# Sorting row numbers by expert instead of rows, in a graph-attention and mixture-of-experts kernel

### What does this kernel compute?

```python
# x: (6250, 256); src, dst: 200000 edges, sorted by dst
x = x + gnn(layernorm(x), src, dst)      # attention over edges, 8 heads of 32
xt = layernorm(x)                         # (6250, 256)
probs = softmax(xt @ Wr + br)             # 8 experts
top_p, top_idx = top_k(probs, 2)
weights = top_p / top_p.sum(-1)
xn = layernorm(xt)
for e in range(8):                        # per expert, needed for its own tokens only
    y[e] = gelu((xn * ln_g[e] + ln_b[e]) @ W1[e] + b1[e]) @ W2[e] + b2[e]
x = x + sum(weights[k] * y[top_idx[k]] for k in range(2))
```

### What does the change do?

The scatters of rows are gone. VectorE turns a token's place into a cell (expert and window of 128 places) and a column, makes one-hot matrices of both, and TensorE's product of the two, over the chunk's 2 x 625 choices, is a list of row numbers for each expert. SyncE stores the lists behind each expert's earlier ones, and stores the normalized rows once, in token order. In the expert stage SyncE loads the row numbers of a group, GpSimd gathers its rows by them, and the result of a group is scattered one group later, after the next gather. List entries that are no token point to spare rows, so the filling of each expert's end is gone too.

```diff
-            def scatters(c):
-                pool.wait_ge(slot_ready, 2 * (c + 1))
-                pool.wait_ge(xn_ready, c + 1)
-                for u in range(C):
-                    for k in range(2):
-                        nc.gpsimd.indirect_dma_start(
-                            xg, bass.IndirectOffsetOnAxis(ap=slot[b][:, 2 * u + k:2 * u + k + 1], axis=0),
-                            xn[:, u, k, :], None).then_inc(sent, 16)
...
+            def list_of(c):
+                pe.wait_ge(cells_ready, 2 * (c + 1))
+                for j in range(2 * C):
+                    mm = nc.tensor.matmul(list_bank, by_cell[:, j, :], by_column[:, j, :],
+                                          start=(j == 0), stop=(j == 2 * C - 1))
+                mm.then_inc(listed, 1)
...
+                step(nc.vector.tensor_tensor(
+                    by_cell[:], m["iota"][0:NP, 0:NX * WINDOWS].unsqueeze(1).to_broadcast(cells),
+                    cell[:].rearrange("p u k -> p (u k)").unsqueeze(2).to_broadcast(cells), ALU.is_equal))
+                nc.vector.tensor_tensor(
+                    by_column[:], m["iota"][0:NP, :].unsqueeze(1).to_broadcast(columns),
+                    column[:].rearrange("p u k -> p (u k)").unsqueeze(2).to_broadcast(columns), ALU.is_equal
+                    ).then_inc(cells_ready, 1)
...
+            def write_lists(c):
+                dve.wait_ge(listed, c + 1)
...
+            def send_lists(c):
+                sp.wait_ge(list_ready, c + 1)
+                if c:
+                    sp.wait_ge(list_sent, 16 * NX * c)
+                _, firsts = nc.values_load_multi_w_load_instructions(
+                    list_first[b][0:1, 0:NX], engines=[sp.engine], min_val=0, max_val=NX * CAP - LIST)
+                for e in range(NX):
+                    sp.dma_start(order[:, bass.ds(firsts[e], LIST)].rearrange("k (a b) -> a k b", b=P),
+                                 lists[b][e * WINDOWS:(e + 1) * WINDOWS]).then_inc(list_sent, 16)
...
+                    sp.dma_start(chunk(normed, c)[part], xn[b][part]).then_inc(xn_stored, 16)
...
-                    sp.dma_start(xrow[:, h, :], xg[bass.ds(rows[h], P), :]).then_inc(row_loaded[h], 16)
+                sp.dma_start(comes_from[:], of_group[0]).then_inc(comes_loaded, 16)
+                sp.wait_ge(goes_taken, taken)
+                sp.dma_start(goes_next[:], of_group[1]).then_inc(goes_loaded, 16)
...
+            def gather(n):
+                    pool.wait_ge(comes_loaded, index)
+                    pool.wait_ge(row_used[h], used)
+                    nc.gpsimd.indirect_dma_start(
+                        xrow[:, h, :], None, normed, bass.IndirectOffsetOnAxis(ap=comes_from[:, h:h + 1], axis=0)
+                        ).then_inc(row_loaded[h], 16)
...
+                with pool.Fori(first, end) as g:
+                    gather(pool.snap(g + 1))
+                    scatter(g)
...
+            gather(0)
             load(1)
             with pool.Fori(0, NX - 2) as e:
                 load(e + 2)
-                scatters(e)
+                groups(e)
```

More of the change, by code:

```diff
@@ L75 @@
 PARAMS = 2 * KD + JH + D
-FILL = TOK
-XROW = D + 1
+WINDOWS = -(-(C * NP + TOK) // P)
+LIST = WINDOWS * P
+assert (CHUNKS - 1) * C * NP + LIST <= CAP and NX * WINDOWS <= P
 def tile(t, n=NP):
@@ L97, in gnn_ffn @@
     skip_rows = nc.dram_tensor("skip_rows", (N, D), F32).ap()
-    xg = nc.dram_tensor("tokens_by_expert", (NX * CAP, XROW), F32).ap()
-    y2 = nc.dram_tensor("results_by_token", (2 * N + P, D), F32).ap()
+    normed = nc.dram_tensor("normed_rows", (N, D), F32).ap()
+    order = nc.dram_tensor("order_by_expert", (2, NX * CAP), I32).ap()
+    y2 = nc.dram_tensor("results_by_token", (2 * N + TOK, D), F32).ap()
     with ExitStack() as ctx:
@@ L139, in gnn_ffn @@
                      expert_inputs=(W1, W2, ln_g, ln_b, b1, b2))
-            edge_route_phase(nc, m, bank, table, x, skip_rows, xg)
-        expert_phase(nc, m, bank, xg, y2, ln_g, ln_b, W1, b1, W2, b2)
+            edge_route_phase(nc, m, bank, table, x, skip_rows, normed, order)
+        expert_phase(nc, m, bank, normed, order, y2, ln_g, ln_b, W1, b1, W2, b2)
         combine_phase(nc, m, y2, out)
@@ L656, in weight_loads, with edge_route_phase @@
             (params[:, B2:B2 + D], b2.to_broadcast([P, D])))
-def edge_route_phase(nc, m, bank, table, x, skip_rows, xg):
+def edge_route_phase(nc, m, bank, table, x, skip_rows, normed, order):
     with ExitStack() as ctx:
@@ L697, in edge_route_phase @@
         xlt = sb("xlt", [P, C * KD, NP])
-        xn = sb("r_xn", [NP, C, 2, XROW])
+        xn = [sb(f"r_xn{b}", [NP, C, D]) for b in range(2)]
         logits, top8, pick8 = sb("logits", [NP, C, NX]), sb("top8", [NP, C, 8]), sb("pick8", [NP, C, 8], U32)
@@ L703, in edge_route_phase @@
         place, junk = sb("place", [NP, C, 2]), sb("junk", [NP, C, 2, NX])
-        slot = [sb(f"slot{b}", [NP, C * 2], I32) for b in range(2)]
-        padding = sb("padding", [P, FILL // P, XROW])
+        window, column, cell = sb("window", [NP, C, 2], I32), sb("column", [NP, C, 2]), sb("cell", [NP, C, 2])
+        by_cell, by_column = sb("by_cell", [NP, 2 * C, NX * WINDOWS]), sb("by_column", [NP, 2 * C, P])
+        lists = [sb(f"lists{b}", [NX * WINDOWS, 2, P], I32) for b in range(2)]
+        list_first = [sb(f"list_first{b}", [1, NX], I32) for b in range(2)]
+        shifted, unused = sb("shifted", [NX * WINDOWS, P], I32), sb("unused", [NX * WINDOWS, P])
+        spare_row, odd, spare_from = sb("spare_row", [NX * WINDOWS, P]), sb("odd", [P, 1], I32), sb("spare_from", [P, 1])
         crow, cwhole = sb("count_row", [1, 6, NX]), sb("count_whole", [1, NX], I32)
@@ L716, in edge_route_phase @@
         rank_bank = bank[4][0:NP, LOGITS + C * NX:LOGITS + 2 * C * NX].rearrange("p (u e) -> p u e", e=NX)
-        assert LOW + HIGH == C * KD and LOGITS + 2 * C * NX <= 512 and LOW // 2 * NP <= 512
+        BASE = LOGITS + 2 * C * NX
+        list_bank = bank[4][0:NX * WINDOWS, SIDE:SIDE + P]
+        assert LOW + HIGH == C * KD and BASE + NX <= 512 and LOW // 2 * NP <= 512 and P <= HIGH * NP
         gathered = sems("gathered", ROWBUF)
@@ L727, in edge_route_phase @@
             "peak_dve", "peak_pe", "windows_moved", "forgotten", "resumed"))
-        skin_loaded, xin_loaded, sent = (sem(s) for s in ("skin_loaded", "xin_loaded", "sent"))
+        skin_loaded, xin_loaded, list_sent, xn_stored = (sem(s) for s in ("skin_loaded", "xin_loaded", "list_sent", "xn_stored"))
         consts, skin_used, x_used, x_added, ex_ready, r_ready, aggregated, std1_ready, var2_ready, std2_ready = (
@@ L731, in edge_route_phase @@
                              "std1_ready", "var2_ready", "std2_ready"))
-        xl_ready, xlt_psum, xlt_ready, logit_psum, mask_ready, ranked, slot_ready, xn_first, xn_ready = (sem(s) for s in (
-            "xl_ready", "xlt_psum", "xlt_ready", "logit_psum", "mask_ready", "ranked", "slot_ready", "xn_first", "r_xn_ready"))
+        xl_ready, xlt_psum, xlt_ready, logit_psum, mask_ready, ranked, cells_ready, listed, list_ready, xn_ready = (
+            sem(s) for s in ("xl_ready", "xlt_psum", "xlt_ready", "logit_psum", "mask_ready", "ranked", "cells_ready",
+                             "listed", "list_ready", "r_xn_ready"))
         route_step, end_step, weight_exp = sem("route_step"), sem("end_step"), sem("weight_exp")
-        counted, count_ready, filled = sem("counted"), sem("count_ready"), sem("filled")
+        counted, count_ready = sem("counted"), sem("count_ready")
         begun = m["begun"]
@@ L814, in _ @@
                 rounds.up_to(c, body)
[L815 to L819, removed]
         @block.tensor
@@ L881, in ranks_of @@
                                  mask[b][:, 1:1 + C, :].rearrange("p u e -> p (u e)"), start=True, stop=False)
[L882 to L886, removed]
+                for v in range(1, C):
+                    nc.tensor.matmul(rank_bank[:, v:C, :], ones16[:],
+                                     mask[b][:, v, :].unsqueeze(1).to_broadcast([NP, C - v, NX]),
+                                     start=False, stop=(v == C - 1))
+                nc.tensor.matmul(bank[4][0:1, BASE:BASE + NX], ones16[:, 0:1], mask[b][:, 0, :], start=True, stop=True
+                                 ).then_inc(ranked, 1)
+            def list_of(c):
[4 more added lines that the diff above has]
+                mm.then_inc(listed, 1)
             for k in range(BUF):
@@ L916, in _ @@
                     ranks_of(c - 1)
+                    list_of(c - 1)
+                    pe.wait_ge(list_ready, c)
                 logits_of(c)
             ranks_of(CHUNKS - 1)
-            pe.wait_ge(slot_ready, 2 * CHUNKS)
+            list_of(CHUNKS - 1)
+            pe.wait_ge(list_ready, CHUNKS)
             nc.tensor.matmul(bank[4][0:1, SIDE:SIDE + NX], ones16[:, 0:1], mask[CHUNKS % 2][:, 0, :], start=True,
@@ L1134, in places @@
                 settle()
[L1135 to L1139, removed]
```

(148 more changed lines are left out.)

19 lines of the change are left out of this document (5 added, 14 removed).

### What did one profiled run look like?

The page is one execution under the profiler, slowest core; times in us unless marked ns, Lnnn a source line. Parts: engine busy times, 40 slices in busy tenths (PEclk is TensorE's granted clock), DMA queues, the critical chain, the costliest instruction groups (busy, mean ns, idle before and its releaser), DMA issues. The chain is left out here.

```text
span 3096.5 us, 44775 instructions
## 1 busy us (share of the span) xinstructions
PE 2013.5 (65%) x12434; PEld 1720.7 (56%) x12435; DVE 1869.4 (60%) x4998; ACT 884.5 (29%) x2265; POOL 1771.1 (57%) x1825
## 2 busy tenths in 40 slices
PE   3855666566666656566565656556553999999980
PEld 2744445454454445354444444444442999999980
DVE  7556665666575566665656566665653666656655
ACT  1321212212132222222222222222222545545540
POOL 1036777777777777777777777777763222212110
PEclk7987887888888878788787878778775999999995
DMA  1543444444344344433444344444444222212118
GB/s 54 167 121 96 108 108 109 109 109 109 108 124 109 108 123 109 119 109 108 120 109 119 109 119 109 120 119 109 120 100 136 72 70 75 71 46 71 44 41 248
DMA packets 195440, 327.77 MB, mean 106 GB/s; under 512 B 72375, under 2 KB 127782, under 8 KB 195380
## 3 DMA queue, kind: packets, MB, share of 16 engines
q0 software_dynamic: 97872, 254.29, 29.6%
q1 hardware_dynamic: 87928, 64.17, 7.8%
q10 hardware_dynamic: 9580, 8.64, 1.0%
HBM read 278.03 MB, written 47.99 MB: 105 GB/s over the span
## 5 line engine op out<-in xcount | busy, mean ns | idle before, releaser
L785 POOL DMA_INDIRECT rows_all<-proj_table,idx x1568 | 1489.6, 950 | 669.8 <-issue 669.8
L849 PE MATMUL banks<-weighed,onehot 128*128 128x264 f32 x3136 | 1051.1, 493 | 689.7 <-DVE weighed L964 689.7
L849 PEld LDWEIGHTS banks<-weighed,onehot 128*128 128x128 f32 x3136 | 716.2, 239 | 853.4 <-issue 715.7
L1242 ACT ACTIVATE banks<-score,neg_bound 128x32 f32<-128x32 f32 x392 | 114.1, 291 | 1432.0 <-DVE score L957 1429.0
L954 DVE TENSOR_TENSOR raw_score<-rows_all,target 128x32 f32<-128x32 f32 x392 | 75.2, 192 | 684.6 <-DMA rows_all<-proj_table,idx 667.8
L964 DVE TENSOR_TENSOR weighed<-rows_all,banks 128x1024 f32<-128x1024 f32 x392 | 474.7, 1211 | 1.5 <-ACT banks L1242 1.1
L1595 POOL DMA_INDIRECT results_by_token<-yrow,goes_to x104 | 108.1, 1039 | 481.8 <-DVE yrow L1555 344.8
L1493 ACT ACTIVATE hid<-banks,params 128x256 f32<-128x256 f32 x416 | 197.7, 477 | 267.9 <-PE banks L1448 261.5
L930 DVE TENSOR_TENSOR onehot<-banks,key_tab 128x512 f32<-128x512 f32 x397 | 270.7, 683 | 0.0
L1543 DVE TENSOR_TENSOR hidl<-hid,hidh 128x256 fp32r<-128x256 f32 x416 | 169.9, 424 | 149.7 <-ACT hidh L1487 149.6
L1448 PE MATMUL banks<-f_xth,w1h 128*128 128x256 f32 x832 | 237.1, 285 | 24.0 <-ACT hid L1493 15.3
(11 more groups left out here) (267 smaller groups left out, 2768.1 us busy)
## 6 DMA issues: line engine op xcount, KB each, us to landing
rows_all<-proj_table,idx POOLq DMA_INDIRECT x1568
rows_all<-in_L_ffn_W_dram POOLq DMA_DIRECT2D x14, 1024.0 KB, 6.6
xrow<-tokens_by_expert SPq DMA_DIRECT2D x106, 128.5 KB
c_y<-results_by_token SPq DMA_DIRECT2D x10, 1120.0 KB
proj_table<-trow SPq DMA_DIRECT2D x10, 577.5 KB
xin<-in_x_dram SPq DMA_DIRECT2D x10, 560.0 KB
skip_rows<-srow SPq DMA_DIRECT2D x10, 560.0 KB
r_skin<-skip_rows SPq DMA_DIRECT2D x10, 560.0 KB
```

The lines of the kernel that those rows point to most:

```text
L785: nc.gpsimd.indirect_dma_start(rows[u][:, i, :], None, table, bass.IndirectOffsetOnAxis(ap=idx[pair][:, col:col + 1], axis=0)).then_inc(ga ...
L849: mm = nc.tensor.matmul(acc_bank[u // 2 % 2][:, 0:ROW], onehot[u][:, i, :], weighed[:, k * SET + i, :], start=(u % 2 == 0 and i == 0), sto ...
L1242: nc.scalar.activation(factor[u % 2], score[k][:], ACT.Exp, bias=m["neg_bound"][:]).then_inc(factor_ready[k], 1)
```

### What were the times without the change?

| what | value |
|---|---|
| median of three runs | 3103.21 us |
| the profiled execution's own time | 3098.19 us |
| its span in the trace | 3096.5 us |
| busy: TensorE / VectorE / ScalarE / GpSimd | 65% / 60% / 29% / 57% |
| granted TensorE clock over the span | 0.824 |
| last row scatter starts | 2349.2 us |
| group loads by SyncE in the expert stage | 2362.9 to 2997.7 us |
| software DMA queue (GpSimd) | 97872 packets, 254.29 MB |

### Did it help?

The edit saved 0.65% of the run time.

The changed kernel takes 3082.33 us (median of three runs, 3081.88 to 3084.92), 20.9 us less than before: ratio 0.9935, 95% interval 0.9912 to 0.9957. The profiled execution's span is 3080.3 us, 16.2 us less.

| stretch | before, us | after, us | difference |
|---|---|---|---|
| start to the first edge gather | 199.4 | 198.1 | -1.3 |
| first to last edge gather | 2085.6 | 1992.8 | -92.8 |
| last edge gather to the first turning of rows (expert stage) | 80.0 | 73.8 | -6.2 |
| first to last turning of rows | 638.8 | 718.9 | +80.1 |
| last turning of rows to the end | 92.6 | 96.6 | +4.0 |

A forecast was written before the change was run, and what follows sets the result against it. The prediction took GpSimd to set the pace through the edge stage. From 3103 us it took 111 and 10 off and gave 48 back: 3030 us, 2985 to 3075 in 8 of 10 cases; faster 0.88.

The forecast's parts named there:

- GpSimd sets the pace of the edge stage, and 70 of the 100 scatters lie on its path: Edge stage: gathers of 0.95 us wait only on issue; scatters of chunks 0 to 6 stand between gathers still to come.
- That is worth 70 x 1.58 = 111 us: Edge stage: 70 scatters at 1.58 us each with their issue gap leave GpSimd's path, saving 111 us.
- The list work is hidden: Edge stage: some 8 us per chunk on VectorE, plus TensorE matmuls and SyncE stores, meet waiting time; row buffers cover 40 us.
- 10 us off between the last gather and the experts: After the last edge gather: list building, eight stores, a dependent load and gather replace three groups of scatters, saving 10 us.
- Six expert starts give 48 us back, 8 us each: Expert stage: row gathers stand behind the next expert's weight loads, costing about 8 us at six experts, 48 us.
- the forecast 7 us: Expert start: two gathers of about 1.3 us and a 2 to 3 us landing end 7 us late, more if queued.
- Elsewhere the gather lands in time: Expert stage, other groups: the gather has most of a 12 us group to land in, so no loss was counted.
- The sum: Whole kernel: 3103 - 111 - 10 + 48 = 3030 us.

### Why was the prediction wrong?

The main cause of the outcome: the change takes 100 us out of the edge and routing part, but in the expert stage it puts the row gathers, and with them the result scatters, behind the next expert's weight loads in GpSimd's program, and that gives some 70 us back. With the weight loads moved behind the first group's gather and scatter, and nothing else, the kernel took 3008.1 us in place of 3082.3. A further 9 us were lost not to the work that the change moves, but to where its tiles fall in memory: with one unused 8-byte tile put in, the kernel took 3073.2 us.

Step by step:

- *GpSimd sets the pace of the edge stage, and 70 of the 100 scatters lie on its path.* Right. With the removed row scatters put back on GpSimd alone, ten per chunk, the kernel took 3193.0 us, and the stretch from the first to the last edge gather grew by 101.6 us.
- *That is worth 70 x 1.58 = 111 us.* Too large; the stretch shrank by 92.8 us. The gaps did go (7 x (17.36 - 1.25) = 113 us), but the gathers together grew by 20 us. Those that now stand beside VectorE's 1.49 us whole-chunk operations take 1.22 to 1.81 us in place of 0.95, which makes some 13 of the 20 us. In the kernel before, scatters stood there and were the ones slowed.
- *The list work is hidden.* Not quite. GpSimd has no new gap at a chunk end, but the gathers beside the one-hot work that builds the lists take 1.10 to 1.18 us in place of 0.95, some 3 us in all. With the scatters put back one gather at each of seven chunk ends took 2.1 us there, and the stretch was 8.8 us longer than in the kernel before.
- *10 us off between the last gather and the experts.* 6.2 us.
- *Six expert starts give 48 us back, 8 us each.* This is the step that failed most: a term that was sized too small. Five starts with the groups behind them cost 67.0 us more (196.28 in place of 129.24 us), 13.4 each, and the first expert 5.1.
  - The gather came later than the forecast 7 us: TensorE waited 10.0 to 11.6 us for rows. The order had been read at expert 0's start, where the weight issues ended 2.3 us after the turning of the next rows; in the same kernel they ended 4.7 to 4.9 us after it at the starts of experts 1 to 5. And behind the weight loads the rows took 4.6 to 5.2 us to land, not 2 to 3.
  - What the wait does to the clock stood at nothing. In the group behind each wait TensorE was never idle, but at a granted clock of 0.80 to 0.90 it took 13.2 to 14.6 us in place of 11.95, 11.2 us in all five.
  - Also not foreseen was that the scatter of the group before stands behind the same loads, and that VectorE won't prepare the next group until it has landed. The gather alone put ahead of the loads brought 1.8 us in the whole kernel; gather and scatter together brought 74.2.
- *Elsewhere the gather lands in time.* Right: TensorE waits for rows at no other group but the very first. But the sum took the groups themselves as unchanged, and each grew from 11.73 to 11.95 us; with the unused tile put in they took 11.73 again.
- *The sum.* It gave 3030 us, with a range of 2985 to 3075, for a measured 3082.33. The saving was put at 121 us and was 99 (22 us less), the loss at 48 us and was 80.1 (32 us more); 4.0 us more at the end and 1.3 less at the start were not in it. That makes 57 us, by which the span fell less than forecast (16.2 us in place of 73).

On the lengthened gathers, the Trainium skill, page "SBUF — State Buffer", section "Who interferes with whom", says that a VectorE instruction with two SBUF inputs contends with a GpSimd instruction that reads SBUF. The trace agrees as far as it goes: the operations beside the gathers of 1.22 to 1.81 us have two SBUF inputs, and both kernels show it at the same place of a chunk's end. VectorE's 1.21 us operation of every round reads one operand from SBUF and one from PSUM, and the 360 gathers that lie beside it for at least 70% of their time take 0.95 us, 0.96 at most. No run here took the two-input operations away.

### What carries over to other kernels?

Work that moves to another engine's queue joins that queue's program order: look not only at how long the new instruction takes, but at what stands ahead of it there, and at everything behind it that must now wait as well. If two things stand behind the same block, moving one ahead may bring nothing (1.8 us here) and moving both everything (74.2). A wait of TensorE can cost more than its length: after some ten idle microseconds the next group took 2.2 us longer at a lower clock, on average over five. A mean duration taken from instructions that are stretched by a neighbour overstates what removing them saves, since the next instruction in line inherits the stretch.

### What did the hardware show that was not expected?

TensorE's rate depended on where its operands lie in SBUF: with the row buffer in front of them 8 bytes per partition shorter, at the same granted clock of 1.00 and never idle, a group of 11.73 us took 11.95, and the weight loads of the first layer 192 ns each in place of 188. An unused tile of 8 bytes behind that buffer gave 11.73 us and 188 ns again, and 9.1 us of the kernel's time.

A gather issued right behind 2 MB of weight loads landed 4.6 to 5.2 us after its start, where the median is 2.9; a scatter issued right behind them landed after 5.2 to 5.5 us, where the median is 2.45.
